# A pool of 13 slots, squares in place, transposes, and an early block, in a four-layer graph kernel

**Trace summary.** The page is one execution under the profiler, slowest core; times in us unless marked ns, Lnnn a source line. Parts: engine busy times, 40 slices in busy tenths (PEclk is TensorE's granted clock), DMA queues, the critical chain, the costliest instruction groups (busy, mean ns, idle before and its releaser), DMA issues.

```text
span 3257.8 us, 35586 instructions
## 1 busy us (share of the span) xinstructions
PE 3191.4 (98%) x15170; PEld 1110.1 (34%) x15170; DVE 988.0 (30%) x1521; ACT 1111.4 (34%) x888; POOL 28.3 (1%) x68
## 2 busy tenths in 40 slices
PE   6999999999999999999999999999999999999997
PEld 2333333333333333333333333333333333333332
DVE  2798898762211455211110000000000221110112
ACT  6000000000000005555576655665555733333310
POOL 0000000000000000000000000000000000000000
PEclk8999999999999999999999999999999999999999
DMA  9999999898888899988899988899888999999998
GB/s 386 414 407 406 398 391 366 326 348 308 328 327 320 291 334 370 335 329 325 302 388 369 352 327 302 325 381 343 327 328 303 350 376 403 399 406 407 400 398 358
DMA packets 160717, 1160.79 MB, mean 356 GB/s; under 512 B 17840, under 2 KB 18224, under 8 KB 19632
## 3 DMA queue, kind: packets, MB, share of 16 engines
q1 hardware_dynamic: 158544, 1153.77, 91.6%
q10 hardware_dynamic: 2016, 4.75, 0.4%
HBM read 1156.35 MB, written 2.10 MB: 356 GB/s over the span
## 4 chain that ended last, share of the span: by engine, by line
PE 90%; DMA 6%; DVE 2%; ACT 1%; issue 0%; POOL 0%; DVEq 0%; ACTq 0%; POOLq 0%; SPq 0%
PE shared_ps L539 71%; PE sum_ps L562 12%; DMA ring<-adj_units 5%; PE shared_ps L562 5%; PE post_ps L635 2%; DVE row_sums L798 2%; DMA bias_sb<-bias_rows 0%; ACT vecs L407 0%; PE turn_ps L601 0%; ACT extra L480 0%; DMA resid<-x_rows 0%; ACT partial L407 0%; ACT row_sums L407 0%; DVE small L665 0%; DVE dtmp L667 0%
## 5 line engine op out<-in xcount | busy, mean ns | idle before, releaser
L480 ACT ACTIVATE extra<-ring 128x2048 f32<-128x2048 f32 x544 | 1030.2, 1907 | 893.4 <-PE shared_ps L539 550.0
L539 PE MATMUL shared_ps<-ring,vecs 128*64 128x512 f32 x5376 | 1236.4, 592 | 3.9 <-ACT extra L480 2.1
L539 PE MATMUL shared_ps<-extra,vecs 128*64 128x512 f32 x5376 | 1234.5, 592 | 0.2 <-ACT extra L480 0.2
L539 PEld LDWEIGHTS shared_ps<-ring,vecs 128*64 128x64 f32 x5376 | 386.2, 137 | 761.2 <-issue 758.3
L539 PEld LDWEIGHTS shared_ps<-extra,vecs 128*64 128x64 f32 x5376 | 386.1, 137 | 758.2 <-issue 755.5
L798 DVE TENSOR_TENSOR row_sums<-row_sums,ring 128x2048 f32<-128x2048 f32 x220 | 504.2, 2292 | 71.1 <-DMA ring<-adj_units 56.0
L777 DVE TENSOR_TENSOR sum_sb<-shared_ps,partial 128x512 f32<-128x512 f32 x35 | 24.1, 690 | 1155.0 <-PE shared_ps L539 1155.0
L562 PE MATMUL shared_ps<-ring,vecs 128*64 128x512 f32 x1216 | 275.2, 601 | 26.7 <-DMA ring<-adj_units 22.0
L562 PE MATMUL sum_ps<-ring,vecs 128*64 128x512 f32 x1280 | 283.9, 594 | 6.7 <-DMA ring<-adj_units 6.7
L769 DVE TENSOR_TENSOR partial<-sum_ps,partial 128x512 f32<-128x512 f32 x59 | 40.8, 691 | 658.9 <-PE sum_ps L562 408.3
L562 PE MATMUL sum_ps<-extra,vecs 128*64 128x512 f32 x800 | 176.8, 593 | 0.0
(11 more groups left out here) (75 smaller groups left out, 602.6 us busy)
## 6 DMA issues: line engine op xcount, KB each, us to landing
ring<-adj_units SPq DMA_DIRECT2D x1080, 1024.0 KB, 7.2
extra<-adj_units SPq DMA_DIRECT2D x20, 1024.0 KB, 13.5
out_rows<-resid ACTq DMA_DIRECT2D x8, 256.0 KB, 7.1
resid<-x_rows ACTq DMA_DIRECT2D x1, 1536.0 KB, 10.4
weights<-w_pairs ACTq DMA_DIRECT2D x1, 576.0 KB, 11.0
resid<-x_rows SPq DMA_DIRECT2D x1, 256.0 KB, 4.0
resid<-x_rows ACTq DMA_DIRECT2D x1, 256.0 KB, 4.2
bias_sb<-bias_rows ACTq DMA_DIRECT2D x1, 96.0 KB, 15.4
```

Source lines behind the costliest of these rows:

```text
L480: nc.scalar.activation(square_slot(key), slot, ACT.Square).then_inc(squared, 1)
L539: last = nc.tensor.matmul(to[i * D:(i + 1) * D, g, :], vecs[:, col * NT + 2 * q + b, (k - 1 + g) % 2, :], srcs[g][:, b, i * BANK:(i + 1) * ...
```

**Starting point.**

| what | value |
|---|---|
| median of the timed runs | 3257.06 us |
| profiled execution / its span | 3259.55 / 3257.8 us |
| TensorE busy (matmul) | 3191.4 us, 98% of the span, 15170 records |
| ScalarE busy / VectorE busy | 1111.4 us (34%) / 988.0 us (30%) |
| bytes moved, mean rate | 1160.79 MB, 356 GB/s |
| chain that ended last, by engine | PE 90%, DMA 6%, DVE 2%, ACT 1% |
| squares on ScalarE | 544 of 1907 ns each |
| wait of TensorE for the bias load, at the first turn | 15.0 us, once |
| mean granted TensorE clock | 0.997 of full speed |

**Task.**

```python
h = relu(layernorm(x))                       # ahead of every layer
# layer 0: two products with adj (sweeps 1 and 2)
for k in range(2): h = tanh(concat([adj @ h, h], 1) @ W[k])
# layer 1: one product (sweep 3)
Ax = adj @ h;  out = 1.0 - 0.1 * h - 0.01 * sum(h * Ax, axis=1, keepdims=True)
# layer 2: three products with adj * adj (sweeps 4, 5, 6)
w = adj * adj
for W, b in ((W0, b0), (W1, b1), (W2, b2)): h = (w @ h) @ W.T + b
# layer 3: one product with the normalised adj + I (sweep 7)
a = adj + I;  deg = a.sum(1);  dinv = deg ** -0.5
out = ((dinv[:, None] * a * dinv[None, :]) @ h) @ W
```

**Patch.** The ring of 8, the 4 extra slots and the tile of row sums become one pool of 13 slots; each load takes the slot that comes free first in the order of the program, and the 13th slot holds the row sums until the second sweep is over. Units are squared in place. Where a unit is needed both raw and squared (sweeps 3 and 6), it is run once raw, then squared, then run "again", one unit behind. Block (0, 1) of strip 0 stays on chip and in strip 2 of sweep 1 runs as an "early" block of sweep 2, whose last shared block then carries only the vectors of sweep 3. Turns, and the post of sweep 3 (whose weight is the identity), become transposes; the tiles of a strip are stored in another order for that. The first turn waits for the identity's load alone.

```diff
-RING = 8
+SLOTS = 13
+
+TWICE = (3, 6)
...
                 block("diag", s - 1, s - 1)
+                if s == 2:
+                    block("early", 0, 1)
...
+EARLY = (0, 1)
+TAKEN = (7, 6)
...
+    if k in TWICE:
+        unit("again", k, T - 1, T - 2, NQ - 1)
     post(k, T - 1)
...
+def twice(unit, k, s, u, q):
+
+    unit("shared", k, s, u, q)
+    if q > 0:
+        unit("again", k, s, u, q - 1)
+    elif u > 0:
+        unit("again", k, s, u - 1, NQ - 1)
+    elif s > 1:
+        unit("again", k, s - 1, s - 2, NQ - 1)
...
-                unit("shared", k, s, u, q)
+                if k in TWICE:
+                    twice(unit, k, s, u, q)
+                else:
+                    unit("shared", k, s, u, q)
...
-        block("shared", s, 0, (0,))
+        block("shared", s, 0, (0, 1))
         post(6, s - 1)
-        block("shared", s, 0, (1, 2, 3))
+        block("shared", s, 0, (2, 3))
...
-    def only_squared(key):
-        return is_squared(key) and not (key[0] == "shared" and key[1] in (3, 6))
-
-    square_no = {key: n for n, key in enumerate(key for key in units if is_squared(key))}
-    squares = list(square_no)
+        return kind == "again" or (kind, k) in (("shared", 4), ("shared", 5)) or (
+            kind == "diag" and k + 1 in BY_SQUARE)
...
+    def load_of(key):
+
+        kind, k, s, u, q = key
+        if kind == "again":
+            return ("shared", k, s, u, q)
+        if kind == "diag" and k == 1 and s in HELD:
+            return ("own", 1, s, s, q)
+        if kind == "early":
+            return ("alone", 1, s, u, q)
+        return key
+
+
+
+    loads = [key for key in units if load_of(key) == key]
+    last_use = {load_of(key): key for key in units}
+    ROWS = SLOTS - 1
+    free_at = [-SLOTS + n for n in range(SLOTS - 1)] + [done(("diag", 2, T - 4, T - 4, NQ - 1))]
+    slot_no, landing, had_slot, loads_in = {}, {}, {}, [[] for _ in range(SLOTS)]
+    for key in loads:
+        slot_no[key] = c = free_at.index(min(free_at))
+        free_at[c] = done(last_use[key])
+        had_slot[key] = loads_in[c][-1] if loads_in[c] else None
+        loads_in[c].append(key)
+        landing[key] = 16 * len(loads_in[c])
...
+    def roles(kind, k, s, u):
+
+        if k not in TWICE:
+            return (1,) if k == 2 and (s, u) == TAKEN else (0, 1)
+        return (0,) if (kind == "shared") == (k == 3) else (1,)
...
-        ring = sb("ring", [P, RING, 2, SW])
-        extra = sb("extra", [P, NQ, 2, SW])
-        vecs = sb("vecs", [P, NTILES, 2, D])
+        slots = sb("slots", [P, SLOTS, 2, SW])
+        vecs = sb("vecs", [P, 2, NTILES, D])
...
-        row_sums = sb("row_sums", [P, 2, SW])
+        row_sums = slots[:, ROWS]
...
-            def wait_for_slot(last):
-
-                if is_kept(last):
-                    sp.wait_ge(unit_done, done(("diag", 1, last[2], last[2], last[4])))
-                elif only_squared(last):
-                    sp.wait_ge(squared, square_no[last] + 1)
-                else:
-                    sp.wait_ge(unit_done, done(last))
-                if last in rows_at:
-                    sp.wait_ge(rows_added, rows_at[last])
-
             for key in loads:
                 kind, k, s, u, q = key
                 row, col = (s, u) if k == 1 else (strip(k, s), strip(k, u))
                 slot, landed, _ = slot_of(key)
-                if is_kept(key):
-                    if kept_no[key] >= NQ:
-                        wait_for_slot(list(kept_no)[kept_no[key] - NQ])
-                elif ring_no[key] >= RING:
-                    wait_for_slot(ring_loads[ring_no[key] - RING])
+                before = had_slot[key]
+                if before is not None:
+                    sp.wait_ge(unit_done, done(last_use[before]))
+                    if before in rows_at:
+                        sp.wait_ge(rows_added, rows_at[before])
+                elif slot_no[key] == ROWS:
+                    sp.wait_ge(rows_folded, T + 1)
...
-                act.wait_ge(landed, count)
-                act.wait_ge(unit_done, done(squares[m - NQ]) if m >= NQ else
-                            block_done("diag", 1, T - 1, T - 1))
-                nc.scalar.activation(square_slot(key), slot, ACT.Square).then_inc(squared, 1)
+                if key[0] == "again":
+                    act.wait_ge(unit_done, done(load_of(key)))
+                else:
+                    act.wait_ge(landed, count)
+                nc.scalar.activation(slot, slot, ACT.Square).then_inc(squared, 1)
...
+                for g in roles(kind, k, s, u):
+                    vectors_of(k + g, col, q)
+                if is_squared(key):
                     upto(squared, square_no[key] + 1)
                 else:
                     pe.wait_ge(landed, count)
-                    if is_squared(key):
-                        upto(squared, square_no[key] + 1)
-                direct = square_slot(key) if only_squared(key) else slot
-                srcs = ((direct, square_slot(key)) if k == 3 else
-                        (square_slot(key), slot) if k == 6 else (direct, direct))
                 for b in range(2):
-                    for g in range(2):
+                    for g in roles(kind, k, s, u):
                         first = opens and b == 0 and not (g == 0 and k == 1 and s == 1)
                         for i in range(NI):
                             last = nc.tensor.matmul(
                                 to[i * D:(i + 1) * D, g, :],
-                                vecs[:, col * NT + 2 * q + b, (k - 1 + g) % 2, :],
-                                srcs[g][:, b, i * BANK:(i + 1) * BANK], start=first,
-                                stop=closes and b == 1 and not (g == 0 and k == 1),
+                                vecs[:, (k - 1 + g) % 2, col * NT + 2 * q + b, :],
+                                slot[:, b, i * BANK:(i + 1) * BANK], start=first,
+                                stop=b == 1 and done(key) == role_done(k, g, s) and
+                                not (g == 0 and k == 1),
...
-                    pe.wait_ge(w_loaded, 16 * NW)
+                    pe.wait_ge(eye_loaded, 16)
                 vectors_of(k, i, 0)
                 vectors_of(k, i, NQ - 1)
                 upto(turn_copied, n)
                 for t in range(NT // 2):
-                    for c in range(2):
-                        last = nc.tensor.matmul(
-                            turn_ps[c * D:(c + 1) * D, t * P:(t + 1) * P],
-                            vecs[:, i * NT + c * NT // 2 + t, (k - 1) % 2, :], ident[:, :],
-                            start=True, stop=True)
+                    pair = vecs[:, (k - 1) % 2, i * NT + 2 * t:i * NT + 2 * t + 2, :]
+                    last = nc.tensor.transpose(turn_ps[:, t * P:(t + 1) * P],
+                                               pair.rearrange("p c d -> p (c d)"), ident[:, :])
...
+                    upto(w_loaded, 16 * NW)
...
-                to = post_ps[:, :].rearrange("p (c t d) -> p t c d", c=2, d=D)
+                to = post_ps[:, :].rearrange("p (t i) -> p t i", i=P)
                 for t in range(NT // 2):
+                    if k == 3:
+                        last = nc.tensor.transpose(to[:, t], src[:, t * P:(t + 1) * P], ident[:, :])
+                        continue
```

More of the change, by code:

```diff
@@ L123, in block @@
         for q in units:
-            unit(kind, 6, s, u, q)
+            if kind == "shared":
+                twice(unit, 6, s, u, q)
+            else:
+                unit(kind, 6, s, u, q)
     block("shared", 1, 0)
     for s in range(2, T):
-        block("shared", s, 0, (0,))
+        block("shared", s, 0, (0, 1))
         post(6, s - 1)
-        block("shared", s, 0, (1, 2, 3))
+        block("shared", s, 0, (2, 3))
         for n in range(1, s):
@@ L137, in last_sweeps @@
     block("lower", T - 4, T - 2, (0,))
+    unit("again", 6, T - 1, T - 2, NQ - 1)
+    block("lower", T - 4, T - 2, (1,))
     post(6, T - 1)
-    block("lower", T - 4, T - 2, (1, 2, 3))
+    block("lower", T - 4, T - 2, (2, 3))
     block("lower", T - 3, T - 2)
@@ L184, in block_done @@
         return done((kind, k, s, u, NQ - 1))
[L186 to L193, removed]
     def is_summed(key):
@@ L203, in is_squared @@
         kind, k = key[:2]
-        return (kind == "shared" and 3 <= k <= 6) or (kind == "diag" and k + 1 in BY_SQUARE)
-    def only_squared(key):
-        return is_squared(key) and not (key[0] == "shared" and key[1] in (3, 6))
-    square_no = {key: n for n, key in enumerate(key for key in units if is_squared(key))}
-    squares = list(square_no)
+        return kind == "again" or (kind, k) in (("shared", 4), ("shared", 5)) or (
+            kind == "diag" and k + 1 in BY_SQUARE)
+    squares = [key for key in units if is_squared(key)]
+    square_no = {key: n for n, key in enumerate(squares)}
     eye_no = {key: n for n, key in enumerate(
         key for key in units if key[0] == "diag" and key[1] == 6)}
```

(88 more changed lines are left out.)

8 lines of the change are left out of this document (2 added, 6 removed).

**Estimate beforehand.** The prediction took TensorE to bound the kernel almost throughout, and the transfers at the start and end. Its terms, 2.5 + 3 + 7 + 10 - 4, gave 18.5 us saved, so 3239 us, range 3229 to 3250.

**Outcome.** Faster: a run takes 0.69% less time than it did.

The changed kernel takes 3235.11 us (median of 4 runs, 3234.71 to 3236.78), against 3257.3 us before in the same comparison: a ratio of 0.9931, 95% interval 0.9914 to 0.9948, or 22.2 us less. Its profiled execution took 3235.06 us, with a span of 3233.3 us, 24.5 us shorter than the span before. Some 2.3 us of these 24.5 are chance: the profiled execution before (3259.55 us) lay that much above the median of its kernel.

The account below looks back on a forecast made before the run.

Parts of the forecast that it names:

- The end: In the last single blocks, entering with 13 slots filled, not 8, saves about 10 of 12.2 us of TensorE idle time.
- The transposes: In sweep 2's turns (4.5 us) and sweep 3's posts (5.3 us), one record replaces two; 7 of 10 us counted.
- The early block: Moves 32 records, 7.1 us, from bound sweep 2 into strip 2 of sweep 1, with 2.8 us of gaps: saves 3 us.
- the prediction's own way to a slower kernel: Strips 1 and 2: four free slots stall transfers some 16 us each, end gains halve, about 3272 us; slower: 0.04.
- The start: First turn waits only for the identity, and more slots end the transfers' stop of a quarter of 10 us: 2.5 us.
- The squares: Squaring in place keeps the number of matmuls; squares late behind split units of sweeps 3 and 6 cost 2 us.

**Why the prediction was right, though some of its terms were not.**

The main cause of the 22.2 us is the deeper pool at the end, 13.1 us of them. In the last single blocks a unit's matmuls take 1.72 us and the load of a unit, 1 MB at about 420 GB/s, some 2.5 us, so TensorE lives there on what has been loaded ahead. With 13 slots it has five more units ahead than with 8, and its idle time behind the last post of the sixth sweep fell from 22.5 to 12.7 us. The five units can be counted: behind 3100 us the queue still issued 43 loads with 13 slots and 48 when the sixth sweep was held to 8. With only 8 slots in that sweep and all else kept, the kernel was 13.1 us slower than the changed one (3248.57 us), and with 10 slots 7.2 us slower (3242.66 us): 2.4 to 2.6 us for each slot, the time of one transfer. Point by point:

- **The end, forecast at about 10 us: right in mechanism, some 3 us too small.** The step said that five more transfers of 2.6 us are in hand, and then took 10 of the 12.2 us of idle time that two windows showed. Idle time behind the post did fall by 9.8 us; the rest is that every wait also lengthens the unit behind it, from 1.72 to 1.94 us of busy time, and TensorE waits 12 times there instead of 26. So the whole five transfers counted, 13.1 us.
- **The transposes (turns, and the post of sweep 3), forecast at 7 us: right, 6.9 us by the trace.** The step took half of the records' time in the turns of sweep 2 (4.5 us) and the posts of sweep 3 (5.3 us), and counted 7 of these 10 us because no row showed how a transpose is issued. With turns and those posts as matmuls again the kernel took 3243.63 us, 8.1 us more; the trace puts 2.9 us to the turns and 4.0 us to the posts, and 1.6 us of the rest lie at the end, where no transpose runs. So the discount was needed, but its size had no working behind it, and that it fitted was luck. A transpose has one record where a matmul has two, and a post of sweep 3 delays the next unit by 0.59 us where it took 1.09 us, not quite half.
- **The early block, forecast as a gain of 3 us: wrong, it costs about 3.5 us.** Without it the kernel took 3232.01 us. The step saw gaps of 2.8 us in strip 2 and put the work into them; it took the place and set the price too low. While the block waits for its turn it occupies four slots, kept diagonal units four more, and four of twelve are left for the stream. The queue's longest wait for a slot that the row sums still needed grew to 23.3 us (15.9 us without the block), the transfers in strip 1 ran at 392 GB/s and not 421, and 4.7 us (up to 6.1 us in other executions) were gone before the early block had even begun. In strip 2 the 6.9 us of work made the strip 6.6 us longer (5.5 us or more in the others). Together that is 11.3 us for the 6.9 us that sweep 2 gave back. This was the prediction's own way to a slower kernel, four free slots in strips 1 and 2, priced at 2 us in the sum and at 32 us in the bad case; in strip 1, where the block only occupied slots, it was 4.7 to 6.1 us.
- **The start, forecast at 2.5 us for the shorter wait and the larger pool: the transfers' stop of a quarter of 10 us did go, but the changed kernel kept nothing of it.** Its first post came 4.3 us earlier and its second 0.2 us later, since the held slots took it. Without the early block the gain stayed and grew to 7.3 us by strip 2, three times the forecast. For the first post either half of the step is enough: without the early block it came at 96.67 us with the wait for all constants put back and at 96.02 us with the short wait and the stream held to 8 slots; with neither, in the kernel before, at 100.34 us. In the whole time the wait put back cost nothing (3231.66 us against 3232.01), while 8 slots cost 3.4 us by strip 2 and 3.1 us in the end (3234.81 us).
- **The squares, forecast to cost 2 us: they cost nothing.** TensorE waited 2.3 us for squares in the whole kernel before and 0.7 us after; sweeps 4 and 5 have the same length to 0.1 us.
- **The sum.** By the trace: end 13.1 us, transposes 6.9 us, start and early block together 6.9 - 4.0 = 2.9 us, and 1.6 us left over, mostly the shorter wait for the first square of sweep 3: 24.5 us of span, 22.2 us in the medians, as the profiled execution before was 2.3 us slower than its median. Start and early block had been entered at 2.5 + 3 - 2 = 3.5 us; in the traces of the kernels with and without the early block they are a gain of 7.3 us and a loss of 4.5 us (3.5 us in the medians). That these two errors of some 5 us cancelled was luck. What the gain had beyond the forecast of 18.5 us is the end (3.1 us) and the squares (2 us that they did not cost, and most of the 1.6 us).

Three things stay open. To which part of the trace before its 2.3 us belong is not known. With 8 slots for the stream of sweep 1 the transfers ran at 406 GB/s from 185 to 270 us, with 12 at 415; whether VectorE's row sums or TensorE held each slot was not separated. And the early block was not tried with slots of its own beside the pool.

**What to carry to other kernels.**

The worth of buffers is not read from the share of a queue that is busy but at the place where the schedule turns from work slower than its loads to work faster than them: here each of the five further buffers gave back 2.4 to 2.6 us, the time of one transfer. No run had more than 13 slots, so where that ends is not shown. A block kept on chip to fill a gap must be charged for the buffers it occupies from its load to its use, above all where the transfers are the bound: here four slots of twelve cost more than the gap that the block was to fill. And an engine's wait, here one of 12.8 us, costs nothing while there are free buffers, so that the transfers go on and the engine can catch up.

**What the runs showed of the hardware.**

A float32 transpose on TensorE leaves one record of 281 to 287 ns in the trace, about as long as one of a matmul of the same shape (288 ns), but a matmul leaves two of them. Four transposes of 128 x 128 took 0.59 us of TensorE's time between units, and the clock stayed at 1.00 around them. The Trainium skill ("TensorE: Matmul & The Clock Gate", Part 4: PE-mode transpose) gives about 275 ns for a 128 x 128 transpose inside a kernel, in bf16; the length of the records here is near that, but back to back they cost half of it each (0.59 / 4 = 0.15 us).

Two 128 x 64 tiles side by side are one 128 x 128 transpose: the 16 turns took 64 records and 10.2 us of busy time where they had taken 256 records and 18.1 us.

At the start TensorE's granted clock was 0.72 and then 0.50 (the lower of its two levels, 1.2 of 2.4 GHz) in the windows from 20 to 30 and from 30 to 40 us of the kernel before, while TensorE waited 15.0 us for the constants, and 1.00 in all windows up to 96 us in the changed kernel. The run that put the wait back, without the early block, had a mean of 0.91 up to 96 us and was no slower for it (3231.66 against 3232.01 us): its DMA share there was 0.99, as without the wait, and the transfers bound.
